# Expert stage of a MetaFormer kernel: the first pair of expert matmuls issued ahead of the broadcasts of rows 4 and 5 and the turn of the gates

### What does this kernel compute?

```python
def _L0_ffn_ref(x, router_w, router_b, expert_w, expert_b):
    B, N, D, C, E, K = (8, 4096, 64, 64, 8, 2)
    router_probs = jax.nn.softmax(x @ router_w + router_b, axis=-1)
    top_p, top_i = jax.lax.top_k(router_probs, K)
    top_p = top_p / jnp.sum(top_p, axis=-1, keepdims=True)
    expert_out = jnp.einsum('bnd,edc->bnec', x, expert_w) + expert_b
    gathered = jnp.take_along_axis(expert_out, top_i[..., None], axis=2)
    return jnp.einsum('bnk,bnkc->bnc', top_p, gathered)
...
    t = t + _L0_ffn_ref(_ln_t(t), L0_ffn_router_w, L0_ffn_router_b, L0_ffn_expert_w, L0_ffn_expert_b)
```

### What does the change do?

`multiply(k, u, 0)`, the first pair of expert matmuls of chunk i + 1, is issued behind the bias matmuls and ahead of the broadcasts of rows 4 and 5 and of the turn of the gates of chunk i + 2. `multiply(k, u, 1)` stays behind them. No instruction is added or removed, and no wait changes.

```diff
                     nc.tensor.matmul(moP[:, :], ebq, gT[two], start=False, stop=False, skip_group_check=True)
+                multiply(k, u, 0)
                 gates_dve(k, u, 1, 4)
                 gates_dve(k, u, 1, 5)
                 i, _, _, pair = chunk(k, u, 2)
...
                         mm = nc.tensor.transpose(gtP[:, t * P:(t + 1) * P], g3[:, c + t * P:c + (t + 1) * P], idb)
                     mm.then_inc(s.gtp, 1)
-                multiply(k, u, 0)
                 multiply(k, u, 1)
                 gates_dve(k, u, 2, 0)
                 gates_dve(k, u, 2, 1)
```

### What did one profiled run look like?

How to read it: one execution, slowest core, us unless ns; L and a number is a source line. 1 busy time by engine, 2 the same in 40 slices (tenths; PEclk the granted TensorE clock), 3 DMA queues, 4 the chain that set the end, 5 groups by cost and what they waited for, 6 DMA issues and landing times. The chain is left out here.

```text
span 822.0 us, 17735 instructions
## 1 busy us (share of the span) xinstructions
PE 698.4 (85%) x4145; PEld 403.3 (49%) x4172; DVE 631.8 (77%) x1910; ACT 497.6 (61%) x1100; POOL 447.6 (54%) x920
## 2 busy tenths in 40 slices
PE   6999995794679999899999886999995899976980
PEld 3666663322544444334343223777773445535870
DVE  4999997464368787878878765777764899987998
ACT  3666663375977787777776211666661456656980
POOL 3555551351277677777777653555650566660480
PEclk9999998796589999999999997999997999998995
DMA  4222210001454454444444212122200444420009
GB/s 145 67 77 64 71 45 1 1 0 65 153 148 113 134 132 116 127 125 125 131 115 104 65 26 77 73 81 79 77 27 1 186 173 179 177 105 1 1 38 372
DMA packets 40671, 78.00 MB, mean 95 GB/s; under 512 B 5424, under 2 KB 5552, under 8 KB 40496
## 3 DMA queue, kind: packets, MB, share of 16 engines
q1 hardware_dynamic: 40624, 77.46, 29.9%
HBM read 18.71 MB, written 16.78 MB: 43 GB/s over the span
## 5 line engine op out<-in xcount | busy, mean ns | idle before, releaser
L1025 DVE TENSOR_TENSOR YA<-PS,YA 128x512 f32<-128x512 f32 x192 | 125.5, 683 | 24.0 <-PE PS L919 17.2
L939 PE MATMUL PS<-YA 128*64 128x512 f32 x512 | 123.8, 605 | 0.0
L870 ACT ACTIVATE YA<-YA,small 64x256 f32 (+1 forms) x128 | 107.3, 838 | 4.6 <-PEq L662 1.3
L815 POOL TENSOR_TENSOR YA<-YA 128x512 f32<-128x512 f32 x64 | 81.6, 1278 | 40.6 <-ACT YA L860 40.6
L310 POOL TENSOR_TENSOR YA<-YA 128x512 f32<-128x512 f32 x64 | 66.8, 1044 | 58.4 <-DVE YA L297 30.8
L264 DVE BATCH_NORM_STATS2 YA<-PS 128x6 f32<-128x64 f32 x512 | 73.0, 214 | 25.1 <-PE PS L256 23.7
L860 ACT COPY YA<-PS 128x512 f32<-128x512 f32 x64 | 37.7, 588 | 54.7 <-PE PS L939 52.3
L919 PE MATMUL PS<-YA 128*128 128x512 bf16 x171 | 62.4, 387 | 8.5 <-DVE YA L1025 2.9
L407 PE MATMUL PS<-YA,W 128*128 128x512 f32 (+1 forms) x128 | 66.7, 603 | 0.0
L301 ACT ACTIVATE YA<-YA,W 128x8 f32<-128x8 f32 x64 | 19.3, 301 | 73.0 <-POOL YA L284 73.0
L823 POOL TENSOR_TENSOR YA<-YA 128x512 f32<-128x512 f32 x32 | 40.8, 1274 | 39.8 <-ACT YA L888 39.8
(11 more groups left out here) (215 smaller groups left out, 1718.9 us busy)
## 6 DMA issues: line engine op xcount, KB each, us to landing
X<-YA SPq DMA_DIRECT2D x64, 256.0 KB, 2.3
YA<-YA SPq DMA_DIRECT2D x128, 128.0 KB, 2.4
X<-x_dram SPq DMA_DIRECT2D x32, 256.0 KB, 2.8
YA<-x_dram SPq DMA_DIRECT2D x32, 256.0 KB, 2.8
YA<-X SPq DMA_DIRECT2D x32, 256.0 KB, 2.3
x_scratch<-YA SPq DMA_DIRECT2D x32, 256.0 KB, 2.3
out_dram<-X SPq DMA_DIRECT2D x16, 512.0 KB, 5.0
W<-wpk_dram SPq DMA_DIRECT2D x1, 1032.0 KB, 6.2
```

What stands on the lines that cost most here:

```text
L815: nc.gpsimd.tensor_tensor(xg[q], xg[q], dup[four][q % 2], ALU.mult).then_inc(s.xgp, 1)
L870: nc.scalar.activation(tst[two][odd * C:(odd + 1) * C, :].rearrange("p (r h c) -> p c r h", h=2, c=C)[:, :, :, h], Yr[q, cols(a, C), cols( ...
L939: mm = nc.tensor.matmul(moP[h * C:(h + 1) * C, :], mw("WE")[:, e * C:(e + 1) * C], xg[2 * e + h], start=False, stop=(e == E // 2 - 1), ski ...
L1025: nc.vector.tensor_tensor(xg[q], gbD[q % 2][:, :], dup[four][q % 2], ALU.mult).then_inc(s.xgd, 1)
```

### How fast was the old version?

| what | value |
|---|---|
| median of 3 runs | 825.09 us (824.71 to 825.27) |
| the profiled execution, its own time | 823.76 us |
| its span | 822.0 us |
| mean granted TensorE clock | 0.932 |
| TensorE matmuls busy | 698.4 us, 85% |
| VectorE busy | 631.8 us, 77% |
| ScalarE busy | 497.6 us, 61% |
| GpSimd busy | 447.6 us, 54% |
| expert matmuls (L939) | 512 records, 123.8 us |
| weighing on VectorE (L1025) | 192, 125.5 us, 683 ns each |

### Faster or slower?

Run time went up by 0.9%.

The kernel with the change takes 832.5 us (831.01 to 833.86, 6 runs) against 825.15 us (824.51 to 825.48, 6 runs) of the kernel before: ratio 1.009, 95% interval 1.0076 to 1.0104, so 7.35 us slower. The profiled execution took 833.86 us (before: 823.76).

A forecast was written before the change was run, and what follows sets the result against it. The prediction took GpSimd's path, closing each pair of steps with about 0.1 us to spare, as the bound: 0.4 us delay less 0.1, over some 15 pairs, adds 4.5 us, giving 829.5 us (range 821 to 833).

The forecast's parts named there:

- a loop through GpSimd, with about 0.1 us to spare in a pair of steps: Expert stage: VectorE's reciprocal releases GpSimd, whose last product releases the second step's last expert matmuls; about 0.1 us to spare.
- One reading: GpSimd in a pair of steps: its gate chain and three more products run with hardly a gap, ending at 419.27.
- VectorE weighs row 4 late in the first step: First step of a pair: the moved expert pair delays row 4's broadcast, so VectorE and then GpSimd run 0.4 us later.
- What TensorE saves turns into a wait at the step's end: TensorE fills its 0.65 us wait ahead of the turn, but then waits for GpSimd at the step's end.
- The size of the delay: First step: row 4 weighed at about 407.36 and not 406.97, 0.4 us later.
- The half of 1.94 us: Length of the moved first expert pair on TensorE, about 406.00 to 406.95, ahead of row 4's broadcast.
- The sum: Whole stage: 0.4 us less the 0.1 to spare is 0.3 us a pair; some 15 full pairs give 4.5 us.
- The way to the other side: VectorE or GpSimd make up 0.4 us; 0.65 us vanishes from 16 pairs, 10.4 us, 814.7 us; chance of faster 0.22.

### Why was the prediction right, and where it was too small?

The change puts the first expert pair (one of the four pairs of a chunk) ahead of the broadcasts of rows 4 and 5 and of the turn of the gates. The pipeline repeats in pairs of steps, with one chain of gate operations on GpSimd in a pair. The kernel got slower because VectorE weighs row 4 0.65 us later, so that chain starts 0.66 us later, and a pair of steps takes 17.42 us in place of 16.90. I forecast 829.5 us, slower by 4.5; measured were 832.5 us, slower by 7.35. Point by point:

1. **What bounds the stage: a loop through GpSimd, with about 0.1 us to spare in a pair of steps. Held.** VectorE's reciprocal in the first step releases GpSimd's chain, and GpSimd's last product releases the last expert matmuls of the second step. With the pair moved in the second step alone, which fills TensorE's wait of 0.65 us ahead of the turn and leaves the first step as it was, a pair of steps went from 16.90 to only 16.80 us. What the forecast did not say is that in the kernel before the loop closes through the turn: TensorE waits there for the last gate operation and has no other wait to the end of the step. With the pair moved in the first step alone that wait grew from 0.65 to 1.35 us and the pair of steps by 0.64; with GpSimd's last product issued earlier and no other change, the pair of steps stayed at 16.90. GpSimd's last product stood only 0.1 us behind this path, and with the change it became what closes the loop. One reading was off without consequence: of the three GpSimd operations behind the chain two are products, and the middle one is the residual sum.

   A page of the Trainium skill, "Perfetto Trace Analysis", section Identifying the Most-Contended Engine, would work on the engine of the highest occupancy first (and judge TensorE by other measures than its matmul busy time, one of them the share of weight loads). In the kernel before, from 230 to 500 us, VectorE was busy 208.6 of the 270 us, GpSimd 194.3 and TensorE 247.1, its weight loads 106.7. By these figures VectorE comes first, and yet the 0.10 us gained in a pair, with the expert pair moved in the second step alone, were all that GpSimd's last product allowed.

2. **The main cause: VectorE weighs row 4 late in the first step. Held.** In the kernel with the change it did so 4.13 us into the step and not 3.48, and GpSimd's chain began at 6.94 us and not 6.28. With the expert pair moved in that step alone, the kernel took 836.76 us (before, in the same comparison, 825.81); with the pair behind rows 4 and 5 but still ahead of the turn, in both steps, row 4 was on time and the kernel took 823.16 us, 2.6 less than the kernel before in the same comparison (825.77). So the slowdown comes from what was put ahead of the two broadcasts, not from moving the expert pair ahead of the turn.

3. **What TensorE saves turns into a wait at the step's end. Held, but TensorE saved less in the middle than forecast.** The last expert pair of the second step now waits 0.53 us for GpSimd's product. The moved pair was also to fill the 0.65 us in which TensorE waits ahead of the turn; 0.56 us of wait still stood there, since the gate operation it waits for is later too. That wait was gone in the two kernels that moved the pair and kept GpSimd's chain on time. With the product for the last expert pair issued ahead of GpSimd's residual sum, 1.27 us earlier, the changed kernel took 823.0 us; the same exchange in the kernel before gave 825.21 us against 825.81, no difference that can be measured. In the first of these two the chain was as late as with the change; only the wait at the end was gone.

4. **The size of the delay: mis-sized.** I took 0.4 us (row 4 weighed at 407.36 and not 406.97); it was 0.65. I had put the expert pair 0.21 us behind the bias matmul, at 0.95 us, and the way from the broadcast to VectorE at 0.41. Measured from the bias matmul at 413.83, the pair came 0.31 us later, row 4 another 1.01 us after that, and VectorE another 0.52 us (415.67): 1.84 us in place of 1.57. The half of 1.94 us was read from two expert pairs in one stream, where the kind of matmul does not change between them.

5. **The sum.** The forecast was 0.3 us a pair times 15. The 12 steady pairs took 0.52 us more each (17.42 against 16.90, 6.3 us in all), close to the 0.66 us of the later chain less the 0.1 there was to spare. The last seven steps cost 0.6 us, together 6.9 us in the profiled executions, close to the 7.35 of the medians (whose interval is 6.3 to 8.6 us). The steps ahead of the stage's first sum took 47.8 us in place of 46.9 in the profile, but that is not shown to be the change's: the granted clock from 230 to 240 us was 0.54 there and 0.83 before, and the two faster kernels, with the pair moved in the second step alone and with it directly behind the broadcasts, took 47.6 and 47.8 us. With the right delay the forecast's own sum, (0.66 - 0.1) x 15, would have been 8.4 us.

6. **The way to the other side, 814.7 us if TensorE's own order were the limit: did not come.** Even where the pair of expert matmuls stands in the second step alone and nothing is delayed, only 0.10 us of the 0.65 in a steady pair came back. That kernel still took 821.66 us against 825.81; 1.5 us of it are from the last seven steps, where the routing runs out, and not all of the rest is placed.

### What carries over to other kernels?

A gap on the busiest engine is worth filling only with work that no other engine's next step has to wait behind: ask of each instruction that gets something put ahead of it who reads its result, and follow that reader to the end of the loop. Here the same pair of matmuls cost 7.35 us ahead of two small broadcasts and gave 2.6 us directly behind them. Where a software pipeline repeats in pairs of steps, lay the loop out for the whole pair: a delay in one step is paid in the other.

### What did the runs show of the hardware?

- One pair of 64-column float32 matmuls between bfloat16 broadcasts takes more of TensorE's time than half of two pairs in one stream: 1.01 us from its start to the next broadcast (414.14 to 415.15), where two together took 1.87 (415.94 to 417.81 in the kernel before). It starts 0.31 us behind the bias matmul, where two such 512-column matmuls follow each other by 0.21 or 0.22 us; what the extra 0.1 us are is open. The Trainium skill, "TensorE: Matmul & The Clock Gate", section Wait — 56ns, not 53.3ns?, has 215.7 ns for that last spacing at full clock; the trace agrees (413.61, 413.83).

```profile
415.94 1.94 PE L939 MATMUL PS<-YA 128*64 128x512 f32 x8
...
417.81 0.60 PE L919 MATMUL PS<-YA 128*128 128x512 bf16 x2
```

- A wait shown ahead of a weight load is not the time lost: 1.41 us of the load's wait for GpSimd (L815) were 0.53 us of the matmul's.
